# Layer 0's cross attention: turning and projecting each batch's context earlier

**Profile.** One profiled execution on the slowest core, in us unless ns is written; L12 is line 12 of the kernel. 1 busy time (PEld: TensorE's weight loads), 2 busy tenths in 40 slices (PEclk: granted clock), 3 DMA queues, 4 the chain that ended last, 5 costly groups with the idle time before them and its releaser, 6 DMA issues. The chain is left out here.

```text
span 1287.1 us, 24385 instructions
## 1 busy us (share of the span) xinstructions
PE 1102.6 (86%) x9402; PEld 731.7 (57%) x9402; DVE 939.0 (73%) x2056; ACT 672.0 (52%) x866; POOL 583.5 (45%) x374
## 2 busy tenths in 40 slices
PE   2867789998889556479999999999999999977697
PEld 1543455555555344256667666666666666657354
DVE  5857567775666443778888888888888888759566
ACT  1232466666666322046666666666666666630485
POOL 6206742234430010037766677776667767760000
PEclk9997699999999887589999999999999999989699
DMA  6003334443323051000100101010010100001130
GB/s 122 2 2 94 85 111 127 138 138 89 96 84 118 2 134 33 0 6 1 52 1 2 51 1 52 1 52 1 4 49 1 47 2 1 1 7 62 38 131 13
DMA packets 69432, 62.76 MB, mean 49 GB/s; under 512 B 29156, under 2 KB 54716, under 8 KB 69188
## 3 DMA queue, kind: packets, MB, share of 16 engines
q1 hardware_dynamic: 67708, 60.59, 17.1%
q10 hardware_dynamic: 1608, 0.62, 0.2%
HBM read 35.16 MB, written 16.46 MB: 40 GB/s over the span
## 5 line engine op out<-in xcount | busy, mean ns | idle before, releaser
L1332 POOL TENSOR_TENSOR x_sums<-x_sums,x_probs 120x800 f32<-120x800 f32 (+1 forms) x176 | 335.1, 1904 | 164.7 <-DVE x_probs_low L1552 162.3
L1481 ACT ACTIVATE x_probs<-psum,x_boost 120x800 f32<-120x800 f32 (+1 forms) x192 | 178.1, 927 | 221.7 <-PE psum L1428 221.7
L1523 DVE CUSTOM_DVE_ANT_0 x_junk<-psum,x_masked 100x480 f16<-100x480 f32 (+1 forms) x384 | 249.1, 657 | 28.7 <-PE psum L1362 17.3
L1552 DVE TENSOR_TENSOR x_probs_low<-x_probs,x_probs_high 120x800 f16<-120x800 f32 (+1 forms) x192 | 241.0, 1255 | 35.5 <-ACT x_probs_high L1487 33.3
L1392 PE MATMUL psum<-x_probs_high,context 120*128 120x400 f16 (+1 forms) x768 | 245.4, 332 | 2.1 <-DVE x_probs_low L1552 2.1
L948 ACT ACTIVATE x_probs<-psum 120x800 f32<-120x800 f32 (+1 forms) x192 | 157.0, 839 | 102.0 <-PE psum L872 95.9
L1000 DVE TENSOR_REDUCE x_max<-psum 128x1 f32<-128x480 f32 (+1 forms) x312 | 178.7, 649 | 23.3 <-PE psum L833 21.7
L1487 ACT ACTIVATE x_probs_high<-x_probs 120x800 f16<-120x800 f32 (+1 forms) x192 | 167.1, 870 | 6.2
L1362 PE MATMUL psum<-context_turned_high,x_queries_high 128*100 128x480 f16 (+1 forms) x384 | 144.2, 382 | 7.5 <-DVE inverse_sums L1539 4.2
L1392 PE MATMUL psum<-x_probs_low,context 120*128 120x400 f16 (+1 forms) x384 | 126.9, 331 | 0.0
L833 PE MATMUL psum<-x_keys_high,x_queries_blocks 128*128 128x480 f16 (+1 forms) x312 | 110.0, 386 | 6.7 <-DVEq L997 5.0
(11 more groups left out here) (229 smaller groups left out, 1672.3 us busy)
## 6 DMA issues: line engine op xcount, KB each, us to landing
x_keys<-x_keys_high SPq DMA_DIRECT2D x64, 90.2 KB, 2.2
x_expert<-in_L_ffn_w SPq DMA_DIRECT2D x16, 256.0 KB, 5.6
expert_parts<-x_expert_halves SPq DMA_DIRECT2D x8, 512.0 KB, 6.6
expert_weights<-expert_parts SPq DMA_DIRECT2D x8, 512.0 KB, 5.0
context<-in_ctx SPq DMA_DIRECT2D x8, 480.0 KB
tile_parts<-x_tile_halves SPq DMA_DIRECT2D x16, 240.0 KB
context<-tile_parts SPq DMA_DIRECT2D x16, 240.0 KB
x_keys<-x_keys_low SPq DMA_DIRECT2D x32, 90.2 KB, 2.2
```

Source lines behind the costliest of these rows:

```text
L1332: ins = pool.tensor_tensor(dst, dst, src, ALU.add)
L1481: nc.scalar.activation(halves(probs[0:r, s % RING, :], HALF), ps[0:r, 2 * (s % 2):2 * (s % 2) + 2, 0:HALF], ACT.Exp, bias=boost[0:r, 0:1], ...
L1523: nc.vector.tensor_tensor_reduce(junk[:, scratch, 0:w], bank[0:S, 0:w], masked[0:S, u, o:o + w], 1.0, -3.0e38, ALU.add, ALU.max, mx[:, a, ...
L1552: nc.vector.tensor_tensor(plow[0:r, s % HALF_RING, :], probs[0:r, s % RING, :], phigh[0:r, s % HALF_RING, :], ALU.subtract).then_inc(sem(" ...
```

**Timings so far.**

| what | value |
|---|---|
| time, median of 3 (lowest to highest) | 1290.9 us (1289.69 to 1294.34) |
| profiled execution, its time and its span | 1288.87 us, 1287.1 us |
| busy over the span | TensorE 1102.6, VectorE 939.0, ScalarE 672.0, GpSimd 583.5 us |
| busy from 150 to 170 us | TensorE 19.78, VectorE 16.70, ScalarE 12.48, GpSimd 7.39 us |
| busy from 170 to 190 us | TensorE 16.29, VectorE 11.66, ScalarE 12.62, GpSimd 11.95 us |
| granted TensorE clock from 90 to 110, 130 to 150, 150 to 170 us | 0.57, 0.53, 1.00 of full speed |

**Reference program.**

```python
x = _layernorm(sa + input_tensor, g1, be1)
ca = _mha(x, encoder_output, encoder_output, Wq2, Wk2, Wv2, bv2, causal=False)
# _mha, per batch b and head h
q = jnp.einsum('bsd,hde->bhse', q_in, Wq)
k = jnp.einsum('btd,hde->bhte', k_in, Wk)
v = jnp.einsum('btd,hde->bhte', v_in, Wv) + bv[None, :, None, :]
scores = jnp.einsum('bhse,bhte->bhst', q, k) * scale
p = jax.nn.softmax(scores, axis=-1)
o = jnp.einsum('bhst,bhte->bhse', p, v)
```

**Patch.** The context of batch b+2 is turned, and its keys are made, during batch b, instead of both for b+1. The maxima and the values of b+1 stay in batch b. The high and low parts of the turned context get two buffers. The turns and keys are no longer the first jobs of a batch: each is followed by two rounds of maxima. Batch 0 also makes the keys of batch 1, so it has 54 jobs; batches 1 to 5 have 51, batch 6 has 44.

The contexts of batches 0 and 1 are turned during the self attention's finish. There TensorE makes the low part itself: it subtracts the high part by a matmul with minus the identity into the same bank, and ScalarE copies both parts.

```diff
-JOBS0 = ([("tr", q, 0) for q in range(TT // TG)] + [("k", c, 0) for c in range(NC)]
-         + [("n", h, c) for c in range(1) for h in range(4)] + [("v", q, 0) for q in range(TT // TG)]
-         + [("n", h, c) for c in range(NC) for h in range(QB) if c or h >= 4] + [("m", 0, 0)])
...
+EARLY0 = [(*job, 0) for job in KEYS0 + MAXIMA0[:4] + VALUES0 + MAXIMA0[4:] + [("m", 0, 0)]]
+AHEAD0 = [(*job, n) for n in range(2) for job in TURNS0]
+def jobs_0(b):
+    n = b + 1
+    if n == NB:
+        return []
+    jobs, rest = [(*job, n) for job in MAXIMA0[:4] + VALUES0 + MAXIMA0[4:14]], [(*job, n) for job in MAXIMA0[14:]]
+    if b == 0:
+        jobs = [(*job, n) for job in KEYS0] + jobs
+    if n + 1 < NB:
+        for k, job in enumerate(TURNS0 + KEYS0):
+            jobs += [(*job, n + 1)] + rest[2 * k:2 * k + 2]
+        rest = rest[2 * len(TURNS0 + KEYS0):]
+    return jobs + rest + [("m", 0, 0, n)]
...
+AHEAD_ORDER = [(i, part) for at in range(len(AHEAD0) + 1)
+               for i, part in ((at, "high"), (at - 1, "low")) if 0 <= i < len(AHEAD0)]
...
@@ finish_attention_phase, tensor
+            for i, part in AHEAD_ORDER if name == "self" else ():
+                _, a, _, n = AHEAD0[i]
+                bank, o, w = ahead_bank(core, i), OFF[TG * a], sum(ROWS[TG * a:TG * a + TG])
+                if part == "low":
+                    pe.wait_ge(sem("ahead_copied"), AHEAD_COUNT[i, "high"])
+                    ins = nc.tensor.matmul(bank[:, 0:w], core.minus16[:, :], core.chigh[:, n, o:o + w],
+                                           start=False, stop=True, skip_group_check=True)
+                else:
...
+                    for t in range(TG * a, TG * a + TG):
+                        at = OFF[t] - OFF[TG * a]
+                        ins = nc.tensor.matmul(bank[:, at:at + ROWS[t]], core.ctx[0:ROWS[t], n, t, :],
+                                               core.ident[0:ROWS[t], 0:ROWS[t]], start=(t == TG * a), stop=False,
+                                               skip_group_check=True)
+                ins.then_inc(sem("ahead_psum"), 1)
             pe.wait_ge(sem("added"), turn + 1)
@@ finish_attention_phase, scalar
+            for k, (i, part) in enumerate(AHEAD_ORDER if name == "self" else ()):
+                _, a, _, n = AHEAD0[i]
+                o, w = OFF[TG * a], sum(ROWS[TG * a:TG * a + TG])
+                act.wait_ge(sem("ahead_psum"), k + 1)
+                nc.scalar.activation((core.chigh if part == "high" else core.clow)[:, n, o:o + w],
+                                     ahead_bank(core, i)[:, 0:w], ACT.Copy).then_inc(sem("ahead_copied"), 1)
...
@@ cross_attention_0_phase, sync
                 def stack_keys(n, u):
                     sp.wait_ge(sem("x0_low_ready"), NC * (n + 1))
+                    if n >= 2:
+                        sp.wait_ge(sem("x0_scores_ready"), STEPS * (n - 1))
...
                 for n in range(1, NB):
                     stack_keys(n, n % 2)
-                    store_turned(n)
                     if n < NB - 2:
                         load_context(n + 2, n % 2)
                     store_tiles(n)
                     store_expert(n - 1)
                     load_expert(n)
+                    if n + 1 < NB:
+                        store_turned(n + 1)
                     shift_rows(n, n % 2)
```

More of the change, by code:

```diff
@@ L80 @@
 TG = 3
-JOBS0 = ([("tr", q, 0) for q in range(TT // TG)] + [("k", c, 0) for c in range(NC)]
-         + [("n", h, c) for c in range(1) for h in range(4)] + [("v", q, 0) for q in range(TT // TG)]
-         + [("n", h, c) for c in range(NC) for h in range(QB) if c or h >= 4] + [("m", 0, 0)])
-assert len(JOBS0) % SIDES0 == 0
+MAXIMA0 = [("n", h, c) for c in range(NC) for h in range(QB)]
+VALUES0 = [("v", q, 0) for q in range(TT // TG)]
+TURNS0 = [("tr", q, 0) for q in range(TT // TG)]
+KEYS0 = [("k", c, 0) for c in range(NC)]
+EARLY0 = [(*job, 0) for job in KEYS0 + MAXIMA0[:4] + VALUES0 + MAXIMA0[4:] + [("m", 0, 0)]]
[12 more added lines that the diff above has]
+    return jobs + rest + [("m", 0, 0, n)]
 JOBS1 = ([("q", q, 0) for q in range(UNIT // HC)] + [("n", h, c) for h in range(UNIT) for c in range(NC)] + [("m", 0, 0)])
-AT_STEP0, AT_STEP1 = spread(JOBS0, WEIGHTS0, *JOB_STEPS0), spread(JOBS1, WEIGHTS1, *JOB_STEPS1)
+ALL_JOBS0 = [jobs_0(b) for b in range(NB)]
+FIRST_JOB0 = [sum(len(jobs) for jobs in ALL_JOBS0[:b]) for b in range(NB)]
+AT_STEP0 = [spread(jobs, WEIGHTS0, *JOB_STEPS0) if jobs else [[] for _ in range(STEPS)] for jobs in ALL_JOBS0]
+AT_STEP1 = spread(JOBS1, WEIGHTS1, *JOB_STEPS1)
 ADDED = {"self": 0, "cross": 1, "ffn": 2, "expert0": 3}
@@ L204, in setup_phase @@
     core.oT = sb("oT", [128, NB, G * S])
+    core.minus16 = sb("minus_identity_half", [128, 128], F16)
     core.row_sums = sb("row_sums", [S, NB, G, J])
@@ L362, in _ @@
                     link(nc.gpsimd.tensor_tensor(parts[:, 1, :], raw, parts[:, 0, :], ALU.subtract))
+                link(nc.gpsimd.tensor_scalar(core.minus16[:, :], core.ident16[:, :], -1.0, None, ALU.mult))
                 pool.wait_ge(sem("self_zeros_ready"), 1)
@@ L537, in _, with ahead_bank @@
                                           ).then_inc(sem("self_oT_ready"), 1)
+def ahead_bank(core, i):
+    return core.ps[:, 4 + i % 2, :]
+AHEAD_ORDER = [(i, part) for at in range(len(AHEAD0) + 1)
+               for i, part in ((at, "high"), (at - 1, "low")) if 0 <= i < len(AHEAD0)]
+AHEAD_COUNT = {step: k + 1 for k, step in enumerate(AHEAD_ORDER)}
 def finish_attention_phase(core, name):
@@ L555, in _ @@
                 ins.then_inc(sem("attention_o_psum"), 1)
+            for i, part in AHEAD_ORDER if name == "self" else ():
[6 more added lines that the diff above has]
+                else:
+                    if i >= 2:
+                        pe.wait_ge(sem("ahead_copied"), AHEAD_COUNT[i - 2, "low"])
+                    if a == 0:
+                        pe.wait_ge(sem(f"x0_context_loaded{n}"), 32)
+                    for t in range(TG * a, TG * a + TG):
[4 more added lines that the diff above has]
+                ins.then_inc(sem("ahead_psum"), 1)
             pe.wait_ge(sem("added"), turn + 1)
@@ L578, in _ @@
         def _(act):
+            for k, (i, part) in enumerate(AHEAD_ORDER if name == "self" else ()):
[4 more added lines that the diff above has]
+                                     ahead_bank(core, i)[:, 0:w], ACT.Copy).then_inc(sem("ahead_copied"), 1)
+            if name == "self":
+                act.wait_ge(sem("ahead_copied"), len(AHEAD_ORDER))
+                act.sem_inc(sem("x0_turned_high"), len(AHEAD0))
+                act.sem_inc(sem("x0_contextT_ready"), len(AHEAD0))
             act.wait_ge(sem("xT_psum"), XT[name])
@@ L622, in cross_attention_0_phase @@
     nc, sem, ps = core.nc, core.sem, core.ps
-    jobs, nj = JOBS0, len(JOBS0)
     KR = 96 + SHIFT
@@ L629, in cross_attention_0_phase @@
         ctx = core.ctx
-        chigh, clow = (t[:, 0, :] for t in (core.chigh, core.clow))
+        chigh, clow = core.chigh, core.clow
         tile_halves = sb("x0_tile_halves", [128, 2, TT, D], F16)
@@ L646, in cross_attention_0_phase, with lane @@
         expert_halves = sb("x0_expert_halves", [D, 2, 2, FF], F16)
-        def lane(k, n, early):
-            if early:
+        def lane(b, k):
+            if b is None:
                 i = k % len(EARLY_BANKS)
-                return ps[:, EARLY_BANKS[i], :], sem(f"early_free{i}"), k // len(EARLY_BANKS)
-            i = k % SIDES0
-            return ps[:, SIDE0 + i, :], sem(f"x0_side_free{i}"), nj // SIDES0 * (n - 1) + k // SIDES0
+                return EARLY0[k], ps[:, EARLY_BANKS[i], :], sem(f"early_free{i}"), k // len(EARLY_BANKS), k + 1
+            p = FIRST_JOB0[b] + k
+            i = p % SIDES0
+            return (ALL_JOBS0[b][k], ps[:, SIDE0 + i, :], sem(f"x0_side_free{i}"), p // SIDES0,
+                    len(EARLY0) + p + 1)
         with nc.Block() as block:
@@ L679, in store_turned @@
                     for r, half in enumerate((chigh, clow)):
-                        sp.dma_start(core.turned_parts[n, r, :, :], half).then_inc(sem("x0_turned_stored"), 16)
+                        sp.dma_start(core.turned_parts[n, r, :, :], half[:, n % 2, :]).then_inc(sem("x0_turned_stored"), 16)
                 def store_tiles(n):
@@ L706, in _ @@
                 store_turned(0)
+                store_turned(1)
                 shift_rows(0, 0)
@@ L799, in _, with job @@
                                      ).then_inc(sem("x0_query_psum"), 1)
-                def job(k, n, u, early=False):
-                    kind, a, c = jobs[k]
-                    bank, free, turn = lane(k, n, early)
+                def job(b, k):
+                    (kind, a, c, n), bank, free, turn, _ = lane(b, k)
+                    u = n % 2
                     pe.wait_ge(free, turn + 1)
@@ L818, in job @@
                         for r, (left, right) in enumerate(((0, chigh), (1, chigh), (0, clow))):
```

(58 more changed lines are left out.)

**Estimate beforehand.** The prediction took one chain per batch, from one turn of the maxima to the next, to bound cross attention. Batches save 5 x 2 + 1 + 6 = 17 us; with batch 0's 4.5 us earlier start, about 22: 1268 us, 1254 to 1281.

**Outcome.** Run time went down by 1.0%.

The changed kernel takes 1278.44 us (median of 4 runs, 1274.94 to 1282.43) against 1290.85 us: a ratio of 0.9899, 95% interval 0.9882 to 0.9915, 12.4 us less. The profiled execution took 1279.23 us, its span is 1277.5 us (before: 1287.1). Over the span TensorE is busy 1109.1 us, VectorE 939.4, ScalarE 675.8, GpSimd 584.1: each within 7 us of before.

A forecast was written before the change was run, and what follows sets the result against it.

The forecast's parts named there:

- Batch 6 at about 32 us: Cross attention's last prepared batch: with no turns and no keys it takes about 32 us, 6 us saved.
- Batches 1 to 5 at about 36 us, 2 us less each: Cross attention's middle batches: about 36 us each, saving 5 x 2 us in all.
- VectorE's idle time around turns and keys: Within a cross attention batch: VectorE's idle time there, some 4 to 5 us, mostly goes.
- TensorE as the next wall: Cross attention: TensorE limits next, 46.27 us busy of 50, or 35 us of a batch, somewhat less without overlaps.
- The 3 us from the turn of the maxima to the next batch's scores stay: Between cross attention batches: the 3 us from the turn to the next scores are not saved.
- The 3 us for the values stay: Within a batch: VectorE's idle 3 us (3.10) while TensorE makes the values are not saved.
- ScalarE's copies give back 1 to 2 us: Within a batch: ScalarE's copies queue among its exponentials, which loses 1 to 2 us of the saving.
- the feared stalls of over 1 us at each of seven copies: Strongest way to a slower time: VectorE stalls at interleaved copies, batch 40 us, whole about 1300 us; slower: 0.05.
- Batch 0 at 37 to 38 us, 1 us less: Cross attention's first batch: about 37 to 38 us, as it makes three keys more; 1 us saved.
- The start of batch 0 4.5 us earlier: Before batch 0: its context's turn leaves the path, so first keys follow the queries about 4.5 us earlier.
- should just fit: Self attention's finish: eight turns take 16 short copies on ScalarE, expected to just fit; TensorE idles 13.08 us there.

**Why the direction was right and the forecast gain nearly twice the measured one.**

The forecast was 1268 us, 22 less than before; 12.4 were measured. The main cause of the gain, and its largest single part, is the last prepared batch: with context and keys made two batches ahead, batch 6 has 44 jobs instead of 51, and takes 31.41 us instead of 38.04. With these seven jobs put back there alone, the batch took 36.87 us and the kernel 1283.9, so about 5.5 of the 12.4 us went.

- **Batch 6 at about 32 us: right.** It was 31.41.
- **Batches 1 to 5 at about 36 us, 2 us less each: too short.** They take 37.65 to 37.84 us, one 36.86; leaving out the batch that a low clock had stretched before, each gained 0.25 to 0.8 us. The step that failed took VectorE's idle time around turns and keys, some 4 to 5 us, as mostly saved, less 1 to 2 for ScalarE's copies. In a middle batch the waits from the turn of the maxima through the keys did shrink, from 7.4 us (3.90, 1.67, 0.90 and four of 0.22) to 5.1 (3.73 and 1.35 at the copies). But 2.0 us came back elsewhere on VectorE: its work grew by 0.55 us, mostly because maxima in pairs cost 0.61 us each and not the 0.573 of the long row; a second wait of 0.47 us at the values is new, while the first shrank by 0.06; and pauses of under 0.2 us between the mixed jobs grew from 0.2 to 1.3 us.
- **TensorE as the next wall, at 35 us a batch or somewhat less: near, but a wait was left out.** It was busy 34.7 us of 38.0 before. The forecast did not count the wait for the row of maxima at each turn, which lies on top of its work: 35.1 us busy and 1.6 waiting are 36.7 of the 37.8. That is an upper bound, for the same matmuls counted as 33.5 us where VectorE took its maxima over half of the columns. There VectorE's work fell by 8.8 us, the batch only by 1.3, to 36.4. With 1.2 us less of TensorE's matmuls a batch fell by 0.2 to 0.6. So neither engine alone sets the batch; no run shows the share of each.
- **The 3 us from the turn of the maxima to the next batch's scores stay: too short.** VectorE's idle time there was 3.6 to 3.8 us at four of six turns, where the row came some 0.9 us later than before, and 2.81 at two. Holding back the DMAs of the keys, which now follow the row closely, changed nothing. Loads of instructions coincide with the late rows; that cause is not shown.
- **The 3 us for the values stay: right, and not to be moved.** It was 3.0 and 0.5. With the values spread over the batch the gap broke into many, and a batch took 38.25 us or more. With two of three matmuls for each value tile left out, 1.2 us of TensorE's busy time, the gap lost 0.33 us and TensorE waited 1.08 for ScalarE's copy. Three banks, emptied in strict order by two engines, tie TensorE, ScalarE and VectorE together there; which share each has stays open.
- **ScalarE's copies give back 1 to 2 us: right.** VectorE's waits for them are 0.45, 0.42, 0.24 and 0.24 us in a batch, so the feared stalls of over 1 us at each of seven copies, which would have led to 1300 us, did not come.
- **Batch 0 at 37 to 38 us, 1 us less: wrong.** It takes 42.54 instead of 39.92, both partly at the lower clock (mean 0.93 and 0.85). The forecast let it save the same idle time as the middle batches and put the three keys more at 1 to 2 us. It still makes the keys of batch 1 before its first maxima, then three keys more for batch 2. VectorE works 29.5 us instead of 27.0 and stays idle 13.1 us, as much as before: 5.4 until the first keys, and 3.0 at the values.
- **The start of batch 0 4.5 us earlier: in part lost.** The forecast said of the turns of two contexts, put into the self attention's finish, that their 16 copies on ScalarE "should just fit". In the profiled execution that failed. The eight turns form a chain through two banks, each turn waiting for the copy two turns back, 2.55 us a turn at the lower clock. It ended 3.1 us behind the layer norm, the first keys came 1.6 us earlier than before, and batch 0 began (the first cast of the turned maxima) 0.5 us earlier. The loss changes with the clock from run to run. In five other executions of the same finish batch 0 began 0.9 to 5.8 us earlier than in the one profile of before, and the order follows the granted clock from 95 to 99 us, from 0.50 to 1.00; over all six the mean is 2.65 us. With four banks in place of two, in an execution whose turns were all at 1.00, the chain ended 6 us ahead of the layer norm and batch 0 began 3.8 us earlier, but the kernel's median fell by only 1.1 us, within the spread of its runs. So what two more banks are worth was not separated from what the clock is.

The forecast's 22 us are thus missed by about 7 in batches 1 to 5, by 3.6 in batch 0, and at the start of the stage by 4.0 in the profiled execution and 1.85 on average, which leaves 7 to 10. What the measured 12.4 has above that was not traced; the stretch at the lower clock in batch 4 of the kernel before, some 2.5 us, is of its size. The measured time lies inside the forecast range of 1254 to 1281 us, 2.6 us below its upper end.

**What to carry to other kernels.**

Before counting one engine's idle time as the gain, look at the engine with the least of it: its busy time, an upper bound, plus the waits that it alone can't avoid shows how far a stage can fall. Here that left some 3 us of a batch, and of the 2 us counted on 0.25 to 0.8 came. Mixing jobs removes long waits, but price what it brings: shorter rows of like instructions, and a pause between each two jobs. Work made further ahead pays where it disappears, at the last stage, and costs where it is bunched, at the first. A chain of two engines through two buffers should be priced by its round trip, at both levels of the clock (1.85 and 2.55 us a turn here), not by the work of one of the engines.

**What was not expected of the hardware.**

A small DMA on the path can be late without a change of its own: the row of 3.2 KB took SyncE 0.84 us to issue at 216.53 and 0.85 at 292.11, yet TensorE's first scores followed the cast by 3.22 and 2.29 us.

```profile
216.53 0.84 SPq L759 DMA_DIRECT2D x_queries<-x_shift  x1
...
292.11 0.85 SPq L759 DMA_DIRECT2D x_queries<-x_shift  x1
```

The Trainium skill says why an issue tells nothing of this (Perfetto Trace Analysis, section on DMA Instruction — HWDGE): the reported time ends when the sequencer is free, and the movement of the data is not in it. The two rows agree.

The extra traffic at the late turn of 216.22 us, 16 KB, is of the size of the packets on one of the two instruction queues. The Trainium skill (Runtime: NRT & Kernel Launch, section Terms) has instructions refilled in 16 KiB blocks, which agrees with the 16.4 KB a packet that the profile shows on that queue. That such loads delay the row is not shown.

The clock under the same finish differed from run to run: TensorE was busy 2.53 of the 4 us from 87 to 91 us in two kernels alike up to there, and in the next 4 us the granted clock was 0.50 (1.2 GHz) in one and 1.00 (2.4 GHz) in the other. Over six such executions batch 0 began at 136.03 us where the clock fell first and at 130.69 where it held longest.
